# The residual written to the output early, the experts' results added to it in memory by one accumulating DMA

### Which function is being tuned?

```python
x = x + 0.5 * ffn(layernorm(x))
x = x + attention(layernorm(x))          # 16 heads of 8, low-rank projections
x = x + 0.5 * ffn(layernorm(x))

def ffn(x):                              # 2048 tokens, H = 128, I = 256, E = 32 experts
    shared_out = (silu(x @ sg) * (x @ su)) @ sd
    logits = x @ gate_w
    e = argmax(logits)
    xs = x * sigmoid(max(logits))
    routed_out = (silu(xs @ gw[e]) * (xs @ uw[e])) @ dw[e]   # each token by its own expert
    return shared_out + routed_out
```

### What was edited?

SyncE stores all four quads of `xres` to `out` in the second step, after the first four loads of `xe` and when all shared-expert adds are done. ScalarE writes half of the experts' results to `yb` in the second step. At the end GpSimd waits for all scatters and for those stores, and issues one DMA that adds `y_dram[1]` to `out` in memory, both seen as 128 rows of 8 KB. The loads of y, VectorE's adds and the stores at the end are gone.

```diff
@@ SyncE, ffn(n)
                 for r in range(4):
                     load(r, r)
+                if n:
+                    sp.wait_ge(shy_added, 2 * QUADS)
+                    for g in range(QUADS):
+                        sp.dma_start(out_view[:, quad(g), :], xres[:, quad(g), :]).then_inc(out_begun, 16)
                 with sp.Fori(1, TURNS // 4) as k:
                     for r in range(4):
                         load(4 * k + r, r)
+                if n:
+                    return
@@ SyncE, end
             ffn(1)
-            for g in range(QUADS):
-                sp.wait_ge(out_ready, g + 1)
-                sp.dma_start(out_view[:, quad(g), :], xres[:, quad(g), :]).then_inc(stored, 16)
-            sp.wait_ge(stored, 16 * QUADS)
+            sp.wait_ge(out_begun, 16 * QUADS)
+            sp.wait_ge(stored, 16)
@@ GpSimd, end
             ffn(1)
+            for i in range(4):
+                pool.wait_ge(y_stored[i], ring_signals(2, i, i))
+            pool.wait_ge(out_begun, 16 * QUADS)
+            rows_of = lambda a: a.rearrange("(p k) h -> p (k h)", p=P)
+            nc.gpsimd.dma_start(rows_of(out.rearrange("b t h -> (b t) h")), rows_of(y_dram[1]), accum_op=ALU.add,
+                                 max_dma_last_dim=8192).then_inc(stored, 16)
@@ ScalarE, y_out
-                    nc.scalar.activation(yb[r % 4][:, :], bank[(4, 7)[r % 2]][:, 0:P], ACT.Copy).then_inc(y_done, 1)
+                    nc.scalar.activation(yb[r % 4][:, :], bank[(4, 7)[r % 2]][:, 0:P], ACT.Copy,
+                                         scale=(1.0, 0.5)[n]).then_inc(y_done, 1)
@@ VectorE, normalize
-                        if use == 3:
-                            ins.then_inc(out_ready, 1)
-                    if use == 3:
-                        return
@@ VectorE, end
             ffn(1)
-            normalize(3)
```

More of the change, by code:

```diff
@@ L234, in build @@
         xn_act_ready = sem("xn_act_ready")
-        out_ready = sem("out_ready")
         xnT_ps = sem("xnT_ps")
@@ L294, in build @@
         proj_added = sem("proj_added")
+        out_begun = sem("out_begun")
         stored = sem("stored")
```

### Where does the old version spend its time?

How to read it: one execution, slowest core, us unless ns; L and a number is a source line. 1 busy time by engine, 2 the same in 40 slices (tenths; PEclk the granted TensorE clock), 3 DMA queues, 4 the chain that set the end, 5 groups by cost and what they waited for, 6 DMA issues and landing times.

```text
span 663.5 us, 13709 instructions
## 1 busy us (share of the span) xinstructions
PE 565.5 (85%) x4582; PEld 218.9 (33%) x4584; DVE 446.8 (67%) x815; ACT 379.8 (57%) x816; POOL 144.4 (22%) x228
## 2 busy tenths in 40 slices
PE   2974999915488999999999999999999968599991
PEld 2644344502221222222222222222223534434440
DVE  6542333446279899999999999999954476234442
ACT  2211344313502899999999999999997611034330
POOL 2472244524500000000000000000000006314542
PEclk9996999967755899999999999999999968779996
DMA  9996222122231000101001010000000001111114
GB/s 224 320 340 193 76 83 85 52 71 95 89 133 46 21 2 3 50 3 37 15 14 38 1 51 2 2 3 2 2 3 1 1 0 42 40 30 55 51 38 136
DMA packets 52303, 40.69 MB, mean 61 GB/s; under 512 B 4905, under 2 KB 49598, under 8 KB 52240
## 3 DMA queue, kind: packets, MB, share of 16 engines
q1 hardware_dynamic: 49168, 35.58, 18.1%
q0 software_dynamic: 3072, 4.28, 2.0%
HBM read 26.85 MB, written 14.88 MB: 63 GB/s over the span
## 4 chain that ended last, share of the span: by engine, by line
PE 57%; DVE 21%; DMA 8%; issue 6%; POOL 2%; SPq 2%; another core or an unknown queue 2%; ACT 1%; POOLq 0%; DVEq 0%; ACTq 0%
PE bank L1192 15%; DVE rowmax L915 15%; PE pair L1169 13%; PE pair L1060 7%; PE bank L1077 5%; DMA xe<-rows 3%; PE pair L1069 3%; PE bank L1181 3%; POOL rows L468 2%; PE pair L984 2%; PE bank L1048 2%; PE pair L1005 2%; PE bank L1202 1%; PE pair L976 1%
## 5 line engine op out<-in xcount | busy, mean ns | idle before, releaser
L915 DVE TENSOR_REDUCE rowmax<-pair 128x1 f32<-128x1024 f32 x256 | 294.8, 1218 | 21.6 <-PE pair L1169 21.6
L675 ACT ACTIVATE arena<-bank 128x512 f32<-128x512 f32 x512 | 276.5, 599 | 30.9 <-PE bank L1181 25.5
L1169 PE MATMUL pair<-k_stack,q_stack 48*128 48x512 bf16 x512 | 164.5, 408 | 15.3 <-DVE rowmax L915 8.9
L1192 PE MATMUL bank<-arena 128*32 128x256 f32 x2048 | 161.2, 393 | 0.2 <-ACT arena L675 0.2
L1181 PE MATMUL bank<-q_stack,k_stack 51*128 51x512 bf16 x512 | 159.7, 386 | 0.5 <-ACT arena L675 0.5
L475 POOL DMA_INDIRECT y<-yb,slot_token x64 | 63.0, 984 | 101.6 <-ACT yb L588 82.2
L865 DVE TENSOR_TENSOR arena<-pair,arena 128x256 f32<-128x256 f32 x64 | 27.2, 425 | 83.0 <-ACT arena L583 65.3
L1192 PEld LDWEIGHTS bank<-arena 128*32 128x32 f32 x2048 | 42.2, 108 | 99.3 <-issue 63.6
L1060 PE MATMUL pair<-w_exp,xeT 128*64 x128 | 69.8, 628 | 0.4 <-ACT xeT L578 0.3
L1062 PE MATMUL pair<-w_exp,xeT 128*64 128x512 f32 x128 | 69.8, 628 | 0.0
L1169 PEld LDWEIGHTS pair<-k_stack,q_stack 48*128 48x128 bf16 x512 | 28.6, 95 | 123.5 <-DVE rowmax L915 84.2
(11 more groups left out here) (134 smaller groups left out, 551.2 us busy)
## 6 DMA issues: line engine op xcount, KB each, us to landing
xe<-rows SPq DMA_DIRECT2D x64, 66.0 KB
w_exp<-in_r_gate SPq DMA_DIRECT2D x4, 1024.0 KB
w_exp<-in_r_up SPq DMA_DIRECT2D x4, 1024.0 KB
w_exp<-in_r_down SPq DMA_DIRECT2D x8, 512.0 KB
rows<-empty_row SPq DMA_DIRECT2D x1, 2112.0 KB, 11.9
rows<-empty_row SPq DMA_DIRECT2D x32, 66.0 KB
xnT<-y SPq DMA_DIRECT2D x8, 256.0 KB, 3.6
q_parts<-arena SPq DMA_DIRECT2D x12, 128.0 KB, 2.6
```

Of the source, the lines that this page charges most:

```text
L675: nc.scalar.activation(prob[c % 2 * GH + HEAD_OF_STEP[k]], ring_bank("score", STEPS * u + i), ACT.Exp, scale=SCALE).then_inc(prob_ready, 1)
L915: nc.vector.tensor_reduce(rowmax[u % 2][:, m:m + 1], pair[j % 2][:, :], AX_X, ALU.max).then_inc(smax_read, 1)
L1169: ins = nc.tensor.matmul(pair[j % 2][:, part * BANK:(part + 1) * BANK], q_stack[r][rows, half, l, t * P:(t + 1) * P], k_stack[r][rows, l, ...
L1192: ins = nc.tensor.matmul(bank[6][32 * h:32 * (h + 1), cols], v_grp[u // 2 % 2][:, c, h, :], prob[c % 2 * GH + h][:, cols], start=(c == 0 a ...
```

### How fast was the old version?

| what | value |
|---|---|
| median of 3 runs | 666.78 us (666.16 to 667.5) |
| the profiled execution's own time | 665.24 us |
| its span in the trace | 663.5 us |
| PE busy | 565.5 us (85%) |
| DVE busy | 446.8 us (67%) |
| ACT busy | 379.8 us (57%) |
| POOL busy | 144.4 us (22%) |
| first of the 32 turns in the second step, PE | 580.87 us |
| last scatter of y issued by GpSimd | 652.13 us |

### Faster or slower?

New time over old: 1.0068, so slower.

The changed kernel is slower: 669.77 us (median of 30 runs, 665.02 to 673.49) against 665.18 us for the kernel of before (30 runs, 661.78 to 668.0). The ratio is 1.0068, with a 95% interval of 1.0054 to 1.0083. The profiled execution took 668.8 us, its span is 667.0 us, against 665.24 and 663.5. All ratios here are worked out from fast runs alone, so they can differ by up to about 0.001 from the quotient of two medians, and one slow run of the kernel of before beside the last experiment (1281.72 us; without it the median there is 662.52 and not 662.72) is in none of them.

A forecast was written before the change was run, and what follows sets the result against it. It bounded the tail after the last scatter's landing at 8.4 us, 0.8 less than now, and allowed 0.3 of stall: 666.8 - 0.8 + 0.3, about 666.3 us, range 663.0 to 671.5.

The forecast's parts named there:

- the tail's sum: Kernel's end, after the scatters land: the new DMA's issue, fixed time and data time, 6.7 to 10.2 us against 9.2.
- its issue: Tail: GpSimd issuing the accumulating DMA, taken as 0.98 us from an indirect DMA's busy time.
- a fixed time: Tail: fixed time of the new DMA, taken as 2.17 us from the last scatter's issue to its landing.
- its data time: Tail: moving 1 MB, about 3.5 us, from the four y loads' 5.66 us less about 2.2 of fixed time.
- a free second stream: Tail: the second stream that the accumulate reads costs nothing, giving a tail of 6.7 us.
- the data time doubled: Tail: the second stream doubles the accumulate's data time, giving a tail of 10.2 us.
- 8.4 in the middle: Tail: middle between 6.7 and 10.2 us, 0.8 less than now.
- The prediction's upper bound: Tail: 10.2 us, if the second stream that is read doubles the accumulate's data time.
- The strongest way to slower: Tail: accumulate at a third of a plain load's rate, tail 13.7 us, time about 671.5 us; slower had chance 0.36.
- The early stores: Second step: four output stores moved ahead of the load of turn 4, mostly hidden, 0.3 us of stall allowed.
- the load of turn 4: Second step: leaves near 582.5 us behind 1 MB of stores, lands near 588; TensorE wants the tile at 588.56.
- The halving on ScalarE: ScalarE: a scale of an activation that runs anyway, claimed to cost nothing.

The follow-up runs named there:

- the last experiment: Kernel of before with only the last of its four output stores (256 KB, plain) issued by GpSimd instead of SyncE: 669.08 against 662.72 us, ratio 1.0104.

### Why was the prediction wrong?

The forecast was 666.3 us, 0.5 below the 666.78 known then, with 0.36 for slower. It was 669.77 against 665.18, 4.6 us slower: within the range of 663.0 to 671.5, but the other way.

- **The main cause: GpSimd's closing DRAIN, which the change exposed.** Each engine has one DRAIN among its closing instructions in the traces of both kernels. The changed kernel's DRAIN on GpSimd ended at 666.8 us, 4.0 us after the accumulating DMA had landed, and the span with it. With it left out of the changed kernel, the time was 665.2 us, ratio 0.9994 to before (0.9974 to 1.0013). Leaving it out of the kernel of before changed nothing (665.52 against 665.56). Before the change the DRAIN ended at 661.0 us, under 9 us of loads, adds and stores by SyncE and VectorE.
- **The step that failed** is the end of the tail's sum. The tail is the time from the last scatter's landing to the end. The sum took the landing of the new DMA for the end of the kernel: its issue, a fixed time and its data time, "1.0 + 2.2 + 3.5 = 6.7 us" with a free second stream, 10.2 with the data time doubled, 8.4 in the middle. GpSimd's closing was put at nothing, without a reason. It ended 4.0 us behind the landing. The kernel of before had a DRAIN of 10.4 us there, hidden by other engines' work.
- **There was also little to win.** The 9.2 us of tail before ran to the span's end, 0.4 us after SyncE had seen its last store land at 663.1. From landing to landing it was 8.8 us before, against the 8.4 of the forecast. Without the DRAIN the changed kernel's tail was 9.2 us, as before.
- **The landing was forecast well, in part by luck.** It came 8.5 us after the last scatter's (654.3 to 662.8). But the sum counted the issue twice: the scatter's 2.17 us from issue to landing start at 652.13, as its busy 0.98 us do. And it left out the 0.7 us from the last scatter's landing to the new DMA's start (654.29 to 655.00). The two errors nearly cancel. The data time was about 5.6 us (7.8 less the fixed 2.2), against 5.25 in the middle of the forecast.
- **The accumulate is slower than a copy, and that made the loss larger.** A plain copy of the same 1 MB by GpSimd landed 5.4 us after its issue, the accumulate 7.8. With the DRAIN in place, the copy gave 667.06 us, ratio 1.0024 (1.0008 to 1.004), so about 1.6 us of the loss stay with a copy, and about 2.9 us come with the accumulate. Without the DRAIN, even the accumulate lost nothing (ratio 0.9994). The prediction's upper bound added 3.5 us for the second stream, a doubled data time, and that was too much: against the copy the accumulate added 2.4 us. That the accumulate reads a second stream was the author's estimate: behind the last scatter the view of DMA counts 144 packets and 1.05 MB for the accumulate and for the copy alike, and both pages have 26.85 MB read from HBM. What the runs show is the 2.4 us.
- **The strongest way to slower was misnamed.** The forecast put it at an accumulate at a third of a load's rate, 13.7 us of tail and 671.5 us. The tail was 12.7 us long, near that, but with no byte moved in its last 4 us. The accumulate's data time of about 5.6 us is 1.6 times the 3.5 us taken for a load, not three times. The reason given for it, that each piece must wait for the old contents, was the author's guess, and no run shows it.
- **The early stores cost nothing that was measured**, as forecast (0.3 us allowed). Added alone to the kernel of before, the ratio was 0.9996 (0.9978 to 1.0014). In the changed kernel the load of turn 4 left at 583.8, 1.3 us later than forecast; 1.1 of these come from the last shared-expert add, which ended at 581.1 in that trace and at 580.0 in that of before. TensorE's matmuls waited for token rows 0.8 us in all, against 0.2, and its weight loads 1.6 against 1.2.
- **The halving on ScalarE cost nothing**: the activation took 278 ns with it and without it.
- **What is left open.** The traces give 3.8 us to the exposed DRAIN (from SyncE's own at 663.0 to the end of GpSimd's at 666.8), while the medians differ by 4.6, and taking it out gave a ratio lower by 0.0074, about 4.9 us. The intervals are 1.0 and 1.3 us wide on each side, so the last microsecond can't be assigned. What GpSimd does in its DRAIN isn't shown either.

### What carries over to other kernels?

The changed kernel ended when its slowest engine had closed, with GpSimd's DRAIN at 666.8 us, and not when its last byte had landed, at 662.8. So before moving the last DMA to another engine, read each engine's closing instructions and ask when each would end with the new last work. Here a DMA issued by GpSimd was followed by at least 4.0 us of DRAIN after its landing. After one 256 KB store it was 6.2 us, and moving that store from SyncE to GpSimd took the kernel to 669.08 from 662.72 us. So in a kernel like this one the last DMAs belong to SyncE, and GpSimd's should land some 7 us ahead of the rest: in five traces the DRAIN ended 4.0 to 6.8 us after the last landing. The accumulates of these runs were all issued by GpSimd, and no run tried another engine. Issued there at the end, an accumulate paid this DRAIN (4.0 us after its landing), or it needed the program's end without it, which on this kernel brought a tie with before (ratio 0.9994) and no gain.

### What did the runs show of the hardware that was not expected?

- GpSimd's DRAIN lasted 8.9 to 11.9 us in five kernels, though all its DMAs had landed 4.0 us (1 MB accumulate, 1 MB copy), 6.2 us (256 KB store) or 6.7 and 6.8 us (the last scatter of the kernel before, and of that kernel with the early stores added) ahead of its end. SyncE's took 12 or 13 ns.
- An accumulating DMA of 1 MB from memory to memory, as 128 rows of 8 KB, took 7.8 and 8.0 us from issue to landing, against 5.4 us for the plain copy; GpSimd was busy with its issue for 0.95 us against 0.60.
